# Second-layer contexts on two column tiles of TensorE, their denominators from key sums of GpSimd, and a shifted interleaving

## The chip, the cores and the metric

The kernel runs on one core of a Trainium2 chip, written by hand for its five engines: TensorE (PE, with its weight loads as PEld), VectorE (DVE), ScalarE (ACT), GpSimd (POOL) and SyncE (SP, which issues DMAs). The metric is the device time in microseconds of one execution; the time before is 462.91 us, the median of three runs (461.87 to 463.69).

## What is computed

Two layers, each of a cross attention and a feed-forward block, with batch B = 4, S = 256 rows and H = 256 columns. Only the second attention and the first feed-forward block matter for the change.

```python
x = x + tanh(g_xattn[0]) * softmax_attention(ctx, ctx, mask, value=layernorm(x))
# first feed-forward: a shared expert, and 8 dense experts of width 176, two weights a row
he = sigmoid(xb @ wg[e].T) * (xb @ wu[e].T);  de = he @ wd[e].T           # bf16
x = x + tanh(g_ffn[0]) * (x_n + shared(x_n) + sum(comb * de))             # x_n = layernorm(x)
# second attention: 16 heads over a latent kv of 64 columns, keys shared by the heads
attn  = softmax(q_r @ k_r.T)                                              # per head, 256 x 256
ctx_c = attn @ kv_rope                                                    # per head, 256 x 64
x = x + tanh(g_xattn[1]) * (ctx_c -> w_kc_kv -> Wo)
# second feed-forward: 8 experts of width 256, two of them per row, rows sorted by expert
x = x + tanh(g_ffn[1]) * moe_top2(layernorm(x))
```

## The kernel before

Each engine has its own instruction list, and the order in each is written out by hand. `run_all` (L66) is one schedule that every engine runs over its own generators: `take` advances a stage by one step, and `spread(a, n, f, m)` mixes n steps of one stage evenly with m steps of another. Semaphores order the engines among themselves; within an engine the list is the queue, so an instruction that waits holds up all that stand behind it.

The first feed-forward of a batch (`ffn0`, steps f) runs interleaved with the second attention of the batch before (`attn1`, steps a). This makes three equal-looking iterations, one for each of the first three batches of the second attention, and a last stage in which the fourth batch's attention runs beside the heads, the plan and the scatter of the second feed-forward; the expert tiles of that block follow and end the program. The steps of `ffn0` are a transpose of the normalised rows, the shared expert, J0 = 11 gate blocks (one 128-column block of gate and of up for all experts, L1200), eight groups of down products (L1232) with the weighing of their results (L1218), and the sum (DVE, L1812), followed by the layer norm of the next attention (statistics L1610 and L1613, rstd on GpSimd L737, normalising L1617).

The steps of `attn1` are:

- queries: transpose of the rows (L1125), the fused projection (L1357), copies by ScalarE (L1018, L1020) and the low parts by GpSimd (`rows_split`, L806, instructions at L804);
- maxima: for each of 16 heads scores with queries as stationary operand (L1376), a maximum on DVE (L1869); beside them the output matmuls of the batch before (L1336), whose results DVE adds in `add_output`;
- contexts: for each head transposed scores with the negative maximum added through an extra row (`scores_T`, L1396 and L1397), the exponential by ScalarE (L1037) into one of three buffers of `probs`, and two steps later `values(h)` (L1417): eight passes with the probabilities as stationary operand, 128 columns wide, against `kv`, which has 64 columns, a column of ones for the denominator, and padding. For each pair of heads DVE takes the reciprocal of the denominators out of PSUM (L1894) and writes the product to `ctxn` (L1896). For each quad of heads `turn_ctx` transposes `ctxn` back by four TensorE transposes (L1435), ScalarE copies the result twice (L1043 for the matmul operand, L1045 in full precision, in one of two buffers `full`) and GpSimd's `ctx_split` (L822) makes the low part; in the last batch DVE does (`split_ctx`, L1876) and ScalarE copies once.

In the schedule before, an iteration mixes the nine steps of the maxima with three gate blocks, then 12 heads with the other eight, then two heads with the down products. ScalarE works the gate blocks: a copy of each (L941), and for each pair the first exponential (L944), a logarithm (L934) and a second exponential (L936); DVE adds one and multiplies (L1781).

Of the kernel before, what the change touches and what calls it, by code (L numbers as in the profile page):

```python
# [17 lines left out]
P = 128  # L18
# [3 lines left out]
DC = 64  # L22
# [43 lines left out]
def run_all(attn0, fold, keys, ffn0, attn1, ffn1_head, weights, plan, tiles):  # L66
# [29 lines left out]
    for b in range(B - 1):  # L96
# [25 lines left out]
        spread(a, NP + 1, f, 3)  # L122
        spread(a, 12, f, J0 + 1 - 3)
        spread(a, 2, f, NE + 2)
# [6 lines left out]
    take(heads[0])  # L131
    take(a)
    take(before, None)
    take(a)
# [46 lines left out]
def flamingo(nc, d, out):  # L181

    ctx = ExitStack()
    with ctx:
# [22 lines left out]
        pT = probs[:, :].rearrange("p (n t s) -> p n t s", n=3, t=T)  # L207
# [22 lines left out]
        kv_all = sb("kv", [P, B * T * (DC + 1) + P - DC - 1])  # L230
        kv = kv_all[:, 0:B * T * (DC + 1)].rearrange("p (n c) -> p n c", n=B * T)
# [5 lines left out]
        rden = sb("rden", [P, 2, 2, T])  # L237
# [9 lines left out]

# [56 lines left out]
        ctxn = passing("ctxn", [P, T, NH, DC])  # L304
# [93 lines left out]
        for n in ("neg_half_set mask_f mask_sum var_eps rstd_ready "  # L398
                  "rope_step kT_ready k_hi k_split stats_done fx_ready f0_ready f2_ready f3_ready zero_set perm_set qk_sb qk_ready s0_ready "
                  "s0_masked max0 exp0 attn0_step x1_ready x2_ready x3_ready half_set w1_hi w1_lo "  # L400
                  "fT0_ready fT2_ready fT3_ready fT0_sb f2_hi f2_lo q_full cT_full fT3_sb fTb_ready su_ready gu_ready gu_sb eg_exp eg_one eg_log eg_ready he_ready "
                  "router_step router_sb router_exp th_ready hs_ready hsT_ready hsT_sb "
                  "d_ready de_sb cde_ready w_used y_sum a_fold a_sb b_fold b_sb m_fold m_hi m_lo g_fold g_hi g_lo act_const "
                  "q_ready q_hi q_split s_ready m_ready mT_ready mT_sb sT_ready p_ready pv_ready ctx_ready pv_step "
                  "cT_ready cT_hi cT_lo o_ready r1_ready chosen_ready rank_ready plan_step slots_ready table_ready wk_ready "
# [84 lines left out]
        def ctx_left(eng, n):  # L490

            eng.wait_ge(S_["cT_full" if n <= 4 * (B - 1) else "cT_lo"], n)

        def bank_v(b, pr):

            return bank[(7, 4 if b < B - 1 else 3)[pr % 2]]
# [39 lines left out]

        def bank_c(b):

            return bank[0 if b < B - 1 else 4]


# [172 lines left out]
        def _(pool):  # L714
# [70 lines left out]
            def rotate():  # L785
# [9 lines left out]
                done(pool.memset(kv[:, :, DC:DC + 1], 1.0), "rope_step")  # L795
                done(pool.memset(kv_all[:, B * T * (DC + 1):], 0.0), "rope_step")
# [25 lines left out]
            def ctx_split(b, ks):  # L822

                for k in ks:
                    pool.wait_ge(S_["cT_full"], 4 * b + k + 1)
                    less(flat(ctxs[:, 1, 2 * k:2 * k + 2]), full[(SPLITS * b + 4 + k) % 2], flat(ctxs[:, 0, 2 * k:2 * k + 2]), "cT_lo")


            X2 = {B: 0, B + 1: 1, B + 3: 2, B + 5: 3}
# [33 lines left out]
        def _(act):  # L863
# [132 lines left out]
            def attn1(b):  # L996
# [30 lines left out]
                if b == 0:  # L1027
                    act.wait_ge(S_["b_fold"], 2)
                for h in range(NH + 4):
                    if h < NH:  # L1030
                        n = NH * b + h
                        act.wait_ge(S_["sT_ready"], n + 1)
                        if n >= 3:
                            act.wait_ge(S_["pv_ready"], n - 2)
# [1058 lines left out]
```

## Time and profile before

| what | value |
|---|---|
| median of 3 runs | 462.91 us (461.87 to 463.69) |
| span of the profiled execution | 459.7 us |
| busy PE / PEld | 391.6 us (85%) / 330.2 us (72%) |
| busy DVE | 261.2 us (57%) |
| busy ACT | 248.4 us (54%) |
| busy POOL | 135.8 us (30%) |
| values (L1417) | 512 records, 67.6 us |
| exponentials (L1037) | 64, 37.5 us |

Busy times are those of one profiled execution, shorter by 3.2 us than the median of the runs. Matmul records overlap, so the sum of their lengths is more than the time that they fill; what a matmul group costs is read from its start to the start of what follows. The granted clock is 1.00 where TensorE ran at 2.4 GHz and 0.50 at 1.2 GHz.

### The profile page before, as it was taken

To read this page: it belongs to the slowest core of one execution; us is meant where nothing else is said; L and a number is where in the kernel's file an instruction comes from. 1 tells how busy PE (TensorE), PEld (TensorE's weight loads), DVE (VectorE), ACT (ScalarE), POOL (GpSimd) and SP (SyncE) were. 2 spreads that over 40 slices of the span, in tenths; PEclk is the share of its full clock that TensorE was granted. 3 is DMA by queue.
4 is the path that set the end of the run, shared out by engine and by line. 5 is a ranking of instruction groups with operands and counts; after the bars stand their busy time and mean duration, and the time that the engine had idled before them with its cause. 6 is when DMAs were issued, how large, how long until landed. Compare 5 with 4: busy or idle time off the path is not lost. (4 is left out here: it accounts for less than half of the span.)

```text
span 459.7 us, 7898 instructions
## 1 busy us (share of the span) xinstructions
PE 391.6 (85%) x2691; PEld 330.2 (72%) x2691; DVE 261.2 (57%) x732; ACT 248.4 (54%) x507; POOL 135.8 (30%) x140
## 2 busy tenths in 40 slices
PE   1659994957988988998998898877999699999996
PEld 0335682546688777988777896766899589898885
DVE  0889434347713457823539623648873258655795
ACT  1013786428189648489466698544465255554332
POOL 4724200007101137102056011243448850000650
PEclk9999996859599999999999999989999989999999
DMA  5996800192011002010011020003236433311321
GB/s 153 300 330 205 104 2 0 32 325 77 2 23 25 3 0 48 1 31 18 2 24 25 1 48 1 2 23 91 75 99 198 159 105 92 98 64 60 91 93 46
DMA packets 30743, 35.37 MB, mean 77 GB/s; under 512 B 5712, under 2 KB 25792, under 8 KB 30448
## 3 DMA queue, kind: packets, MB, share of 16 engines
q1 hardware_dynamic: 26304, 28.11, 20.3%
q0 software_dynamic: 4400, 6.75, 6.5%
q8 instruction: 22, 0.36, 0.3%
q14 instruction: 17, 0.14, 0.1%
HBM read 25.61 MB, written 7.60 MB: 72 GB/s over the span
## 5 line engine op out<-in xcount | busy, mean ns | idle before, releaser
L1417 PE MATMUL bank<-kv,probs 128*128 128x128 f32 x512 | 67.6, 275 | 5.3 <-ACT negmT L1010 4.8
L1417 PEld LDWEIGHTS bank<-kv,probs 128*128 128x128 f32 x512 | 62.5, 192 | 6.2 <-issue 6.2
L1037 ACT ACTIVATE probs<-bank 128x512 f32<-128x512 f32 x64 | 37.5, 593 | 17.3 <-PE bank L1397 17.2
L1869 DVE TENSOR_REDUCE negm<-bank 128x2 f32<-128x512 f32 x64 | 41.4, 688 | 5.1 <-PE bank L1376 4.8
L1396 PE MATMUL bank<-Qs,Kh 128*128 128x256 f32 x128 | 39.0, 326 | 0.0
L1376 PE MATMUL bank<-Kh,Qs 128*128 128x256 f32 x128 | 32.1, 346 | 7.7 <-ACT fold_d L1020 3.0
L941 ACT ACTIVATE gu_all<-bank 128x512 bf16<-128x512 f32 x44 | 25.9, 593 | 19.9 <-PE bank L1200 19.7
L752 POOL TENSOR_TENSOR W<-w_in,W 128x512 fp32r<-128x512 f32 x24 | 29.9, 1277 | 21.3 <-issue 21.3
L741 POOL TENSOR_SCALAR veps<-mv 128x2 f32<-128x2 f32 x12 | 2.7, 226 | 110.4 <-DVE mv L1613 110.4
L1357 PE MATMUL bank<-f2s,Mq 128*128 128x256 f32 x192 | 29.2, 309 | 5.1 <-DVE f2s L1853 2.6
L1397 PE MATMUL bank<-Qm,Kl 65*128 65x256 f32 x128 | 33.5, 284 | 0.0
L1555 PE MATMUL bank<-W,Qm 128*128 (+1 forms) x114 | 32.4, 421 | 0.4 <-DVE Qm L1978 0.4
L1336 PE MATMUL bank<-Go,ctxs 128*128 128x256 f32 x192 | 30.9, 282 | 1.4 <-DVE ctxs L1881 1.4
L1357 PEld LDWEIGHTS bank<-f2s,Mq 128*128 128x128 f32 x192 | 26.2, 207 | 7.8 <-DVE f2s L1853 3.8
L1376 PEld LDWEIGHTS bank<-Kh,Qs 128*128 128x128 f32 x128 | 21.8, 215 | 11.9 <-DVE negm L1869 4.8
L1097 ACT ACTIVATE gt<-bank 128x256 f32<-128x256 f32 x35 | 13.5, 385 | 31.0 <-PE bank L1555 30.9
L1894 DVE RECIPROCAL rden<-bank 128x4 f32<-128x4 f32 x32 | 5.8, 180 | 42.9 <-PE bank L1417 42.9
L1200 PE MATMUL bank<-fTb,late 128*128 128x256 bf16 x176 | 27.9, 287 | 0.5 <-ACT gu_all L941 0.5
L1232 PE MATMUL bank<-late,egh 128*128 128x256 bf16 x144 | 21.6, 286 | 7.6 <-DVE egh L1781 7.2
L1807 DVE TENSOR_SCALAR des<-des,comb 128x256 bf16<-128x256 bf16 x64 | 16.9, 311 | 19.6 <-ACT des L961 12.9
L774 POOL DMA_INDIRECT ga<-ys,slot x12 | 11.6, 966 | 54.0 <-DMA ys<-y 50.6
L1336 PEld LDWEIGHTS bank<-Go,ctxs 128*128 128x128 f32 x192 | 26.1, 188 | 1.7 <-DVE ctxs L1881 1.6
(213 smaller groups left out, 914.9 us busy)
## 6 DMA issues: line engine op xcount, KB each, us to landing
Qm<-Qs SPq DMA_DIRECT2D x32, 128.0 KB
xs<-f3A SPq DMA_DIRECT2D x1, 2432.0 KB, 9.9
Qm<-xs SPq DMA_DIRECT2D x19, 128.0 KB, 2.1
ys<-y SPq DMA_DIRECT2D x19, 128.0 KB, 2.0
w_q<-in_wq SPq DMA_DIRECT2D x2, 1024.0 KB, 17.9
w_o<-in_woT SPq DMA_DIRECT2D x1, 2048.0 KB, 10.9
w_in<-in_L_ffn_Wg SPq DMA_DIRECT2D x8, 256.0 KB, 4.8
w_in<-in_L_ffn_Wu SPq DMA_DIRECT2D x8, 256.0 KB, 3.0
```

The source lines that it names most:

```text
L752: done(pool.tensor_tensor(w1_matrix(e, m, 1), w_in[:, k % NWIN].rearrange("p (c i) -> p c i", c=IC), w1_matrix(e, m, 0).bitcast(F32), ALU. ...
L941: done(act.activation(flat(gu[:, j]), bank0(b, j)[:], ACT.Copy), "gu_sb")
L1037: done(act.activation(flat(pT[:, n % 3]), bank1(b, FILL_ST + h)[:], ACT.Exp), "p_ready")
L1200: ins = pe.matmul(bk[:, a * S:(a + 1) * S], w[:, c, j * P:(j + 1) * P], fTb[:, c], start=(c == 0), stop=(c == 1))
L1336: ins = pe.matmul(bank[4][:, t * H:(t + 1) * H], ctxs[:, pc, pr, t * P:(t + 1) * P], Go[:, pg, pr], start=(pr == 0 and k == 0), stop=(pr = ...
L1357: ins = pe.matmul(bk[:, j * S:(j + 1) * S], Mq[:, pm, c, pr * P:(pr + 1) * P], f2s[:, pf, c * S:(c + 1) * S], start=(k == 0), stop=(k == l ...
L1376: ins = pe.matmul(bk[:, t * S:(t + 1) * S], Qs[:, par, pr, t * P:(t + 1) * P], Kh[:, kb], start=True, stop=True)
L1396: pe.matmul(o, Kh[:, kt], Qs[:, par, pr], start=True, stop=False)
L1397: ins = pe.matmul(o, Kl[0:DC + 1, kt], Qm[0:DC + 1, qm_at(h)], start=False, stop=True)
L1417: ins = pe.matmul(bank_v(b, h // 2)[:, at:at + P], pT[:, n % 3, lt, t * P:(t + 1) * P], kv_all[:, frm:frm + P], start=(lt == 0), stop=(lt ...
L1555: ins = pe.matmul(bank_g(i)[:], x_of(i, px, c), weights_of(i, (2 * pw + c) * 512, 512), start=(k == 0), stop=(k == len(ps) - 1))
L1869: done(dve.tensor_reduce(negm[:, :, max_at(h)], rows(bank1(b, FILL_S + h)), AX.X, ALU.max, negate=True), "m_ready")
```

## The change

A context is no longer one stationary block of probabilities per 128 rows. `context(q, j)` keeps a 128x64 block of `kv` stationary, streams the probabilities of a head 256 wide, and puts the two heads of a pair on the two column halves of TensorE: their contexts come out transposed, on PSUM partitions 0 to 63 and 64 to 127. TensorE's transposes `turn_ctx` and the buffer `ctxn` go. The denominators are a matmul of their own, `denominators(q)`: a 128x64 block of ones against the sum over the two halves of the keys, which GpSimd forms for every head in `sum_keys`; in the last batch there is no `sum_keys`, and the two halves are accumulated on TensorE. DVE's `weigh_ctx(q)`, once for a quad, transposes the denominators in blocks of 32 by 32 out of PSUM, takes the reciprocal of one column in 32, transposes it back (broadcast), and multiplies the contexts out of PSUM into a buffer `full`; ScalarE's second copy of the contexts goes. Seven buffers of probabilities take the place of three. In the last batch the outputs are run quad by quad on two banks, their sum with x is split in halves, and some waits name other semaphores.

In the schedule the maxima run beside five gate blocks in place of three, ten heads beside the other six, and four heads beside the down products; in the last stage the first head of the second feed-forward starts behind the rest of the batch before.

The core of the diff:

```diff
-        spread(a, NP + 1, f, 3)
-        spread(a, 12, f, J0 + 1 - 3)
-        spread(a, 2, f, NE + 2)
+        spread(a, NP + 1, f, 5)
+        spread(a, 10, f, J0 + 1 - 5)
+        spread(a, 4, f, NE + 2)
...
-    take(heads[0])
     take(a)
     take(before, None)
+    take(heads[0])
...
+            def sum_keys(b, hs):
+                for n in range(NH * b + hs[0], NH * b + hs[1]):
+                    pool.wait_ge(S_["p_ready"], n + 1)
+                    if n >= 4:
+                        pool.wait_ge(S_["pv_ready"], 2 * (n // 4))
+                    done(pool.tensor_tensor(key_sums[n % 4], p_rows(n, 0), p_rows(n, 1), ALU.add), "p_sum")
...
                 if n in X2 and b:
-                    ctx_split(b - 1, (0, 1))
+                    sum_keys(b - 1, (0, 8))
+                    ctx_split(b - 1, (0,))
+                    sum_keys(b - 1, (8, 12))
+                    ctx_split(b - 1, (1,))
+                    sum_keys(b - 1, (12, 16))
...
-                        done(act.activation(flat(ctxs[:, 0, 2 * k:2 * k + 2]), bank_c(b)[:], ACT.Copy), "cT_hi")
-                        if b < B - 1:
-                            done(act.activation(wait_full(act, b, 4 + k), bank_c(b)[:], ACT.Copy), "cT_full")
+                        done(act.activation(flat(ctxs[:, 0, 2 * k:2 * k + 2]), full[(SPLITS * b + 4 + k) % 2], ACT.Copy), "cT_hi")
...
+                def context(q, j):
+                    n = NH * b + 4 * q + 2 * j
+                    pe.wait_ge(S_["p_ready"], n + 2)
...
+                    for lt in range(T):
+                        for par in range(2):
+                            ins = pe.matmul(bank_ctx(b, q)[par * DC:(par + 1) * DC, j * S:(j + 1) * S], kv[:, b * T + lt], p_rows(n + par, lt),
                                             start=(lt == 0), stop=(lt == 1))
+                def denominators(q):
+                    n = NH * b + 4 * q
+                    if b < B - 1:
+                        pe.wait_ge(S_["p_sum"], n + 4)
...
+                    for j in range(2):
+                        for lt in range(T if b == B - 1 else 1):
+                            for par in range(2):
+                                i = n + 2 * j + par
+                                ins = pe.matmul(bank_den[par * DC:(par + 1) * DC, j * S:(j + 1) * S], ones[:],
+                                                p_rows(i, lt) if b == B - 1 else key_sums[i % 4],
+                                                start=(lt == 0), stop=(lt == 1 or b < B - 1))
...
-                    if 2 <= h <= NH + 1:
-                        values(h - 2)
-                    if h >= 7 and (h - 7) % 4 == 0:
-                        turn_ctx((h - 7) // 4)
+                    if h % 4 == 3 and h < NH:
+                        done(context(h // 4, 0), "pv_ready")
+                    if h % 4 == 1 and 5 <= h <= NH + 1:
+                        context(h // 4 - 1, 1)
+                        done(denominators(h // 4 - 1), "pv_ready")
...
+                def weigh_ctx(q):
+                    dve.wait_ge(S_["pv_ready"], 2 * (4 * b + q + 1))
+                    whole = wait_full(dve, b, 4 + q)
+                    share = shares[b == B - 1]
...
+                    done(dve.transpose(whole, bank_den[:]), "den_turned")
+                    own(dve, "den_turned")
+                    done(dve.reciprocal(rden[:], whole.rearrange("p (n c) -> p n c", c=32)[:, :, 0]), "pv_step")
+                    own(dve, "pv_step")
+                    done(dve.transpose(share, rden[:, :, None].to_broadcast([P, T * S // 32, 32])), "pv_step")
+                    own(dve, "pv_step")
+                    done(dve.tensor_tensor(whole, bank_ctx(b, q)[:], share, ALU.mult), "ctx_ready")
...
-                    if h >= 3 and h % 2 and h <= NH + 1:
+                    if h >= 6 and (h - 6) % 4 == 0:
+                        weigh_ctx((h - 6) // 4)
```

## Rows read from the trace of the kernel before

**Rows 1.** Second batch by stage: from:to, length, busy of five engines, clock, DMA, GB/s

```profile
178.92:192.24 13.32, 12.02 (x98) 11.18 (x95) 12.32 (x19) 5.63 (x10) 5.87 (x5) 1.00 0.01 2
192.24:215.34 23.10, 19.98 (x174) 19.00 (x172) 8.34 (x28) 21.39 (x42) 2.21 (x3) 1.00 0.11 24
215.34:226.96 11.62, 11.02 (x85) 8.52 (x85) 4.91 (x18) 6.52 (x12) 1.28 (x1) 1.00 0.00 1
226.96:235.01 8.05, 6.92 (x58) 6.29 (x56) 5.97 (x16) 3.83 (x7) 2.48 (x3) 1.00 0.01 2
```

**Rows 2.** Timeline of ScalarE in the contexts: start, length, what

```profile
209.10 0.63 ACT L944 ACTIVATE egh<-gu_all 128x512 bf16<-128x512 bf16 x1
209.64 0.61 ACT L934 ACTIVATE ex<-egh 128x512 f32<-128x512 bf16 x1
210.28 0.63 ACT L936 ACTIVATE egh<-ex 128x512 bf16<-128x512 f32 x1
210.82 0.58 ACT L1037 ACTIVATE probs<-bank 128x512 f32<-128x512 f32 x1
211.30 0.59 ACT L941 ACTIVATE gu_all<-bank 128x512 bf16<-128x512 f32 x1
211.92 0.42 ACT L944 ACTIVATE egh<-gu_all 128x256 bf16<-128x256 bf16 x1
```

**Rows 3.** Timeline of TensorE at the first down products; brackets: idle before, and releaser

```profile
215.34 1.14 PE L1232 MATMUL bank<-late,egh 128*128 128x256 bf16 x9 [1.80 <-DVE egh L1781]
216.24 0.36 PE L1396 MATMUL bank<-Qs,Kh 128*128 128x256 f32 x1
...
216.80 1.05 PE L1417 MATMUL bank<-kv,probs 128*128 128x128 f32 x8
217.69 0.49 PE L1232 MATMUL bank<-late,egh 128*128 128x256 bf16 x3
```

**Rows 4.** Timeline of DVE and TensorE in the second meeting

```profile
227.24 0.69 DVE L1812 TENSOR_TENSOR f<-bank,f 128x512 f32<-128x512 f32 x1 [0.49 <-PE bank L1218]
...
234.27 0.69 DVE L1853 TENSOR_TENSOR f2s<-bank,f2s 128x512 fp32r<-128x512 f32 x1 [0.36 <-ACT f2s L1001]
...
231.64 0.63 PE L1125 MATMUL bank<-ident,f 128*128 128x128 f32 x4 [0.37 <-ACT fT L1045]
...
235.01 1.70 PE L1357 MATMUL bank<-f2s,Mq 128*128 128x256 f32 x12 [0.39 <-DVE f2s L1853]
```

**Rows 5.** Timeline of GpSimd at the first scatter

```profile
343.40 1.12 POOL L761 DMA_INDIRECT xs<-f3A,slot  x1 [1.15 <-DVE slot L1962]
```

**Rows 6.** Chain that ended last, behind the scatters: start, length, what

```profile
363.63 2.01 DMA Qm<-xs
```

**Rows 7.** Timeline of TensorE around a group that has a 128x64 stationary block

```profile
85.77 1.08 PE L1325 MATMUL bank<-w_o,w_kv 128*64 128x256 f32 x8
86.79 0.72 PE L1232 MATMUL bank<-late,egh 128*128 128x256 bf16 x5
```

**Rows 8.** Groups by line on DVE: shapes, count, busy us, mean ns, idle before

```profile
L1894 DVE RECIPROCAL rden<-bank 128x4 f32<-128x4 f32 x32 | 5.8, 180 | 42.9 <-PE bank L1417 42.9
...
L1896 DVE TENSOR_TENSOR ctxn<-bank,rden 128x256 f32<-128x256 f32 x32 | 13.6, 424 | 1.1
```

**Rows 9.** Timeline of TensorE in the first meeting

```profile
94.95 1.11 PE L1125 MATMUL bank<-ident,f 128*128 128x128 f32 x4 [3.26 <-DVE f L1617]
...
98.82 2.93 PE L1357 MATMUL bank<-f2s,Mq 128*128 128x256 f32 x12 [1.41 <-DVE f2s L1853]
```

**Rows 10.** The same stretch as a window, columns as in rows 1

```profile
95.00:98.80 3.80, 2.18 (x8) 1.38 (x8) 1.85 (x4) 1.20 (x2) 0.47 (x1) 0.50 1.02 298
```

**Rows 11.** A group by line on GpSimd

```profile
L797 POOL TENSOR_TENSOR f3A<-f3A 128x256 f32<-128x256 f32 x1 | 0.7, 727 | 0.0
```

**Rows 12.** Timeline of GpSimd and DVE in the third iteration

```profile
245.30 2.61 POOL L804 TENSOR_TENSOR Qs<-fT,Qs 64x512 fp32r<-64x512 f32 x2
245.35 1.24 DVE L1721 CAST comb<-comb_b 128x16 f32<-128x16 bf16 x1
```

More of the change, by code:

```diff
@@ L246, in flamingo @@
         zero = f3A[:, 0:H]
+        key_sums = [f3A[:, at:at + S] for at in (0, 256, 1024, 1280)]
+        shares = [f3A[:, 512:1024], f[:, 1].rearrange("p t h -> p (t h)")]
         NJ = 2 * NS - 1
@@ L488, in wait_full, with p_of, p_rows, values_done @@
             return full[(SPLITS * b + i) % 2]
[L490 to L496, printed above, removed]
+        def p_of(n):
+            return (probs if n % NPT < 3 else more_probs)[:, n % NPT % 3 * 512 if n % NPT < 3 else (n % NPT - 3) * 512:][:, 0:512]
+        def p_rows(n, lt):
+            return p_of(n)[:, lt * S:(lt + 1) * S]
+        def values_done(n):
+            q, i = divmod(n, 4)
+            return 2 * q + (1 if n < NH * (B - 1) and i < 2 else 2)
+        def bank_ctx(b, q):
+            return bank[((0, 4) if b < B - 1 else (2, 3))[q % 2]]
+        def bank_o(b, t):
+            return bank[4 + t][:, 0:H] if b == B - 1 else bank[4][:, t * H:(t + 1) * H]
+        bank_den = bank[7]
         def qm_at(h):
@@ L1418, in values @@
                                             start=(lt == 0), stop=(lt == 1))
[L1419 to L1429 removed]
+                    return ins
@@ L1430, in turn_ctx @@
+                def denominators(q):
+                    n = NH * b + 4 * q
+                    if b < B - 1:
+                        pe.wait_ge(S_["p_sum"], n + 4)
+                    if q:
+                        pe.wait_ge(S_["den_turned"], 4 * b + q)
                     else:
-                        pe.wait_ge(S_["hsT_sb"], 2 * (b + 2))
+                        pe.wait_ge(S_["mT_sb"], 2 * (b + 1))
                     for j in range(2):
-                        for t in range(T):
-                            pr = 2 * k + j
-                            ins = pe.transpose(bank_c(b)[:, j * S + t * P:j * S + (t + 1) * P],
-                                               flat(ctxn[:, t, 2 * pr:2 * pr + 2]), ident[:])
@@ L1450, in attn1 @@
                 if b == B - 1:
-                    for t in range(T):
-                        for pr in range(NP):
-                            output(b, t, pr)
+                    for q in range(4):
+                        for t in range(T):
+                            for pr in (2 * q, 2 * q + 1):
+                                output(b, t, pr)
                     yield
@@ L1842, in add_output @@
                 dve.wait_ge(S_["o_ready"], b + 1)
-                done(dve.scalar_tensor_tensor(x[:, b], rows(bank[4]), tgate[:, 1:2], x[:, b], ALU.mult, ALU.add), "x3_ready")
+                if b == B - 1:
+                    done(dve.scalar_tensor_tensor(x[:, b, 0], bank_o(b, 0), tgate[:, 1:2], x[:, b, 0], ALU.mult, ALU.add), "x3_half")
+                    done(dve.scalar_tensor_tensor(x[:, b, 1], bank_o(b, 1), tgate[:, 1:2], x[:, b, 1], ALU.mult, ALU.add), "x3_ready")
+                    own(dve, "x3_half")
+                else:
+                    done(dve.scalar_tensor_tensor(x[:, b], rows(bank[4]), tgate[:, 1:2], x[:, b], ALU.mult, ALU.add), "x3_ready")
                 own(dve, "x3_ready")
@@ new lines, in weigh_ctx @@
+                def weigh_ctx(q):
+                    dve.wait_ge(S_["pv_ready"], 2 * (4 * b + q + 1))
+                    whole = wait_full(dve, b, 4 + q)
+                    share = shares[b == B - 1]
+                    if q or b:
+                        own(dve, "ctx_ready")
+                    if b == 0 and q == 0:
+                        dve.wait_ge(S_["rope_step"], 5)
+                    done(dve.transpose(whole, bank_den[:]), "den_turned")
[5 more added lines that the diff above has]
+                    done(dve.tensor_tensor(whole, bank_ctx(b, q)[:], share, ALU.mult), "ctx_ready")
```

108 lines of the change are left out of this document (39 added, 69 removed).

## The prediction, made before the result was known

> **What bounds the kernel now.** I first read the busy time by stage. The second batch of the second layer (169.55 to 235.01 us) repeats to the hundredth in the third, so I cut it into five stages: queries A, maxima B, contexts with gate blocks C, down products D, and the meeting E, where both halves wait for one another [rows 1]. TensorE is busy through most of every stage, but not every stage is its own: in C ScalarE is busy 21.4 of 23.1 us and TensorE 20.0. The ScalarE timeline shows its pace: an exponential takes a slot of 0.48 us, the exponential of a gate pair 0.54, its logarithm and second exponential 0.64 and 0.54 [rows 2]. The TensorE timeline shows C's end: the down products start at 215.34 after 1.80 us of idle, released by L1781, which follows ScalarE's last gate work [rows 3]. So C belongs to ScalarE. D belongs to TensorE: its matmuls follow without gaps and DVE (4.9 us) and ScalarE (6.5) have room [rows 1]. E is a chain: sum of the down products L1812 at 227.24, statistics, rstd on GpSimd, normalising, first transposes 231.64, queries 235.01 [rows 4]. B is shared by TensorE and DVE's maxima. In the last batch the chain that ended last runs over GpSimd's scatter (from 343.40) to the load at 363.63 [rows 5, 6]; TensorE's outputs are not on it.
>
> **The change, part by part.** One execution has a span of 459.7 us; the median of the runs is 462.9, so 3.2 us lie around the span, and I carry changes of the span over one to one.
>
> *Matmuls.* A head now costs one slot of scores (0.56 us, 216.24 to 216.80) and one of values (0.89 us, to 217.69) [rows 3]. The new form (stationary 128x64, moving 256 wide, fp32, the two halves of the PSUM partitions in turn) stands in the trace as L1325: eight passes, four matmuls, take 1.02 us until the next other matmul starts, so the two column tiles do overlap [rows 7]. With about 0.1 us for the way in (an estimate) half a quad's context costs 1.1 us, and with its denominators on the key sums (eight more passes, 0.86) 2.0. A quad was 4 x 0.89 = 3.56 plus four transposes of 128 columns, 0.45 at the pace of a pass of the values (eight in 0.89), 4.0 in all; it becomes 3.1, in the last batch (denominators over both key halves) 4.0. TensorE gains about 0.9 x 12 = 11 us of work. That is not yet time.
>
> The Trainium skill (TensorEngine Tiling (Array Packing), Key Properties) says that a change of tiling mode drains TensorE, which speaks against this change: it switches in and out eight times a batch. L1325's 1.02 us are 0.13 over four steps of 0.22 [rows 3, 7], which agrees with a small loss on the way out. Without drains the sum would come out some 0.5 us lower in each D.
>
> *C, ScalarE's stage.* Two heads and two gate blocks leave it. ScalarE loses two exponentials (0.96), two gate copies of the same size (0.96), one pair's exponential (0.54) with the 0.15 that the copy ahead of it takes beyond 0.48, one inversion (1.18), and three of four context copies (1.44): the second copy of each quad goes, and the second quad's first copy moves to D. That is 5.2 us. I give back 0.4, because TensorE's fourth scores wait for the second exponential, which is queued behind an inversion: C goes from 23.1 to 18.3 us. TensorE has some 14 us of work in it: ten slots of scores (5.6), two quads (6.2) and six gate blocks (2.4). The wait of the values on the copied maxima falls too, within this. **-4.8 us in each of three batches, -14.4.**
>
> *B.* Two gate blocks come in at some 0.4 us each (four matmuls, of which nine take 0.9 us from 215.34 to 216.24 [rows 3]); one fills a wait: +0.5, **+1.5**. DVE has 1.0 us to spare there [rows 1].
>
> *D, TensorE's stage.* Before: two heads of 1.45 us and 0.6 of waits (11.02 busy of 11.62 [rows 1]). After: four slots of scores (2.24), half a context (1.1) and half with denominators (2.0), 5.3 against 3.5: +1.8 (bounds 1.3 to 2.4), **+5.4**.
>
> *The weighing on DVE.* Eight pairs of a reciprocal and a product (0.18 + 0.42 [rows 8]) a batch become four chains: transpose out of PSUM, reciprocal, transpose, product, each waiting for the one ahead. No row has a DVE transpose; the nearest is a 128x512 operation that reads PSUM, L1812's 0.69 us [rows 4]. I take 0.65 for a transpose; 0.65 + 0.18 + 0.65 + 0.69 and three waits make 2.3 us. Bounds are 1.6 (transposes at half) and 3.6 (at double).
>
> *E.* The third quad's weighing is ahead of L1812 in DVE's queue, and its denominators are TensorE's second last work before the last down sum. So L1812 starts 2.4 us after that sum instead of 0.28: +2.1. Then, between the two groups of transposes, TensorE runs the last half context with denominators, 2.0 us where one slot of values took 0.89: +1.1. The first transposes no longer wait for the full context copy, 0.37 [rows 4]: -0.35. E grows by 2.85 in the first two meetings, **+5.7**. In the third the order is also changed (the weighing before the head's normalising): between 0 and 2.3, I take +1.0, since the wait for rstd covers a part. GpSimd's rstd is now queued behind the sums of heads 12 to 15, but these end before the statistics do.
>
> *A.* The fourth quad's weighing follows L1853 on DVE, and ScalarE's context copy waits for it ahead of the query copies. L1853 ends at 234.96, the weighing 2.3 later, the copy (0.48) at 237.75; the query copies could begin when the queries end, at 236.71 [rows 4]. They come 1.05 us later: **+2.1** for two batches.
>
> *Last batch.* Its matmuls cost the same. The outputs start earlier, but the scatter ends the stage. The plan on DVE stands behind a weighing of 2.3 us in place of a pair of 0.6, less 0.4 for the earlier outputs: **+1.3**, all of it passed on by the scatter [rows 5, 6].
>
> Sum so far: -14.4 + 1.5 + 5.4 + 5.7 + 1.0 + 2.1 + 1.3 = +2.6 us.
>
> *The clock.* In E TensorE has two scores and half a context (2.2 us) and then nothing until the first transposes at about 2.4 + 4.05 = 6.45 (231.64 - 227.24 = 4.40 from L1812, less 0.35): an idle of 4.2 us. After the idle of 3.26 us before 94.95 the granted clock is 0.50, the lower level of 1.2 GHz; the first queries then take 2.93 us where they take 1.70 at 2.4 GHz [rows 4, 9, 10]. I charge 1.2 us for those and as much for the projection behind them (an estimate by the same ratio), less 0.45 that the ScalarE delay in A covers: 1.95 in two batches, **+3.9**. Bounds: 0 if the clock holds, and 8.5 if the context work of E also runs at half speed (+1.8 each) and the third meeting follows.
>
> *GpSimd's sums.* 48 additions of 128x256, 0.73 us each [rows 11, 12], ride in GpSimd's free time. While GpSimd ran L804, a cast of 16 elements took DVE 1.24 us [rows 11, 12]. I charge nothing: the gate operations have slack. High bound: two held instructions a batch on the path, 6 x 0.73 = 4.4 us. The Trainium skill (Advanced Engine Details and Errata, VectorE Performance Modes) has the rule: the second DVE port to SBUF is shared with GpSimd, and the two block each other. The cast's 1.24 us agrees; by that rule the high bound could be met, by the slack it is not.
>
> Total: +2.6 + 3.9 = +6.5 us, so 466.2 in the span and **469.4 us**.
>
> **Rivals.** (1) The clock holds through the meetings: +2.6, 465.5 us. For: the waits of 1.80 us were passed at full clock [rows 3, 1]. Against: 4.2 us is longer than the 3.26 that did not. (2) On the other side: the weighing does not lengthen the meeting. If the stall ahead of L1812 stays under some 0.3 us (weighing in a fraction of my 2.3 us, or the last down sum arriving two microseconds after the denominators), E costs only 1.1 - 0.35 in two meetings and A nothing: -14.4 + 1.5 + 5.4 + 1.5 + 1.0 + 1.3 = -3.7, no idle that drops the clock, 459.2 us. For: a DVE transpose stands in no row. Against: four dependent instructions over 512 elements. (3) TensorE's queue sets the time throughout, as its long busy time in every stage suggests [rows 1], and the 11 us come off whole: 451.9 us. Against: C's end waits for ScalarE. (4) The change doesn't do what it says: the column tiles take turns. Then each half context costs 0.86 more and each denominator too: 2.6 in D and 1.7 in E per batch, 12.9 us more, 482 us. Against: L1325's 1.02 us [rows 7].
>
> **How the numbers follow.** Forecast 0.45 (its own range 465.5 to 475), rival 1 0.18, rival 2 0.20, rival 3 0.11, rival 4 0.06. The range reaches to rival 2 below and takes the high bound of the clock and a part of the held instructions above: 459 to 477. This kernel can be told from no change from about 0.5% on (2.3 us). Faster: rival 3 and most of rival 2, 0.27. Same: the rest of rival 2, some of rival 1: 0.19. Slower: 0.54.
>
> **What would show it.** C near 18 us and ScalarE full in it; D near 13.4; from the last down sum to L1812 over 2 us; an idle of TensorE near 4 us ahead of L1125 with granted clock 0.5 behind; DVE transposes near 0.65 us; L1325-like spacing of the contexts; the scatter's first issue about a microsecond later within the last batch. I am wrong if C does not shrink (ScalarE was not its bound), if E keeps its 8.05 us, or if TensorE is dense in E.

## The result and the profile after

The changed kernel takes 474.91 us (median of 4 runs) against 462.39 before (median of 4, the three runs of the table above and one more): a ratio of 1.0257, 95% interval 1.0219 to 1.0295. It is slower, as forecast, and the time lies inside the stated range, but the loss is twice the one forecast: the profiled execution has a span of 472.3 us instead of 459.7, 12.6 more where the sum had 6.5. One run of the changed kernel, 480.62 us at a mean clock of 0.918, is a slow one and not in the ratio.

The windows of the changed kernel over its second iteration, the stages A to E in turn (D ends here with TensorE's last weighing matmul), and then over the last stage, from its first queries to the first matmul of the expert tiles; columns as in [rows 1]:

```profile
169.23:179.43 10.20, 8.87 (x60) 7.76 (x61) 5.84 (x21) 7.66 (x15) 5.63 (x5) 1.00 0.22 52
179.43:194.42 14.99, 12.79 (x105) 11.77 (x103) 13.80 (x22) 8.62 (x15) 5.85 (x5) 1.00 0.01 2
194.42:212.96 18.54, 14.58 (x117) 10.46 (x115) 8.76 (x22) 16.92 (x33) 8.79 (x13) 1.00 0.13 30
212.96:226.10 13.14, 13.14 (x99) 9.32 (x100) 6.23 (x20) 7.49 (x13) 3.39 (x4) 1.00 0.01 2
226.10:237.87 11.77, 7.00 (x42) 4.07 (x40) 8.03 (x17) 2.91 (x5) 5.05 (x7) 0.86 0.00 0
...
307.16:379.74 72.58, 62.36 (x435) 50.25 (x435) 44.30 (x123) 28.98 (x57) 37.52 (x37) 0.85 0.33 100
```

The last stage of the kernel before, in the same columns:

```profile
302.61:367.05 64.44, 54.29 (x451) 51.65 (x451) 39.29 (x121) 28.75 (x57) 37.06 (x36) 0.98 0.37 112
```

All stages of both kernels by the same cuts, in us:

| stretch | before | after | difference | forecast |
|---|---|---|---|---|
| start to the first queries | 98.82 | 100.50 | +1.68 | 0 |
| A, three iterations | 11.71, 9.37, 9.37 | 12.04, 10.20, 10.20 | +1.99 | +2.1, and 3.9 of the clock |
| B | 15.46, 13.32, 13.32 | 13.19, 14.99, 14.98 | +1.06 | +1.5 |
| C | 23.89, 23.10, 23.10 | 18.62, 18.54, 18.54 | -14.39 | -14.4 |
| D | 11.58, 11.59, 12.09 | 13.13, 13.14, 13.52 | +4.53 | +5.4 |
| E | 8.08, 8.09, 9.71 | 11.76, 11.77, 12.04 | +9.69 | +6.7 |
| last stage | 64.44 | 72.59 | +8.15 | +1.3 |
| tiles to the end | 92.61 | 92.53 | -0.08 | 0 |

Every stage from A on went the way that was forecast. The largest miss is the last stage; next come A, which did not pay the clock's 3.9 us, and E, which paid 3.0 us more than its sum.

DVE's timeline in the second meeting (start, length, what; idle before and releaser in brackets) answers to [rows 4]:

```profile
226.10 0.72 DVE L1919 STREAM_TRANSPOSE fT<-bank 128x512 f32<-128x512 f32 x1 [1.87 <-PE bank L1455]
226.85 0.25 DVE L1921 RECIPROCAL rden<-fT 128x16 f32<-128x16 f32 x1
227.14 0.71 DVE L1923 STREAM_TRANSPOSE f3A<-rden 128x512 f32<-128x512 f32 x1
227.89 0.69 DVE L1925 TENSOR_TENSOR fT<-bank,f3A 128x512 f32<-128x512 f32 x1
228.49 0.68 DVE L1833 TENSOR_TENSOR f<-bank,f 128x512 f32<-128x512 f32 x1
```

The weighing takes 2.39 us, from 226.10 to 228.49, and the sum of the down products (L1833, L1812 before) waits behind it, though its last matmul began at 225.99. TensorE's timeline of the same meeting, with the same two groups at the end of D above the first "...":

```profile
224.11 1.08 PE L1438 MATMUL bank<-more_probs,kv 128*64 128x256 f32 x8
225.02 1.03 PE L1455 MATMUL bank<-f3A,ones 128*64 128x256 f32 x8
225.99 0.39 PE L1239 MATMUL bank<-des,ident_b 128*128 128x256 bf16 x2
...
231.71 0.66 PE L1148 MATMUL bank<-ident,f 128*128 128x128 f32 x4 [3.36 <-DVE f L1638]
232.29 0.51 PE L1438 MATMUL bank<-probs,kv 128*64 128x256 f32 x1
...
233.88 1.93 PE L1455 MATMUL bank<-f3A,ones 128*64 128x256 f32 x8
235.74 0.72 PE L1148 MATMUL bank<-ident,f 128*128 128x128 f32 x4
```

At the end of D half a context takes 0.91 us and the denominators 0.97. In the meeting, after 3.36 us of idle, the same two take 1.59 and 1.86: the granted clock is at its lower level, and the second transposes start 1.57 us later for it.

### The profile page after: what moved, and what is told of

Read it like the earlier page. It is cut to its first block and busy times, and to the rows that moved or that the text cites. A ratio compares the mean times of both kernels' runs of the same rounds, so it can differ in the third digit from the quotient of the medians.

```text
span 472.3 us, 7650 instructions
## 1 busy us (share of the span) xinstructions
PE 389.9 (83%) x2531; PEld 298.3 (63%) x2531; DVE 286.0 (61%) x733; ACT 242.5 (51%) x495; POOL 170.0 (36%) x187
## 5 line engine op out<-in xcount | busy, mean ns | idle before, releaser
L1399 PE MATMUL bank<-Kh,Qs 128*128 128x256 f32 x128 | 30.3, 323 | 8.9 <-DVE negm L1895 3.5
L1380 PE MATMUL bank<-f2s,Mq 128*128 128x256 f32 x192 | 30.6, 318 | 8.2 <-DVE f2s L1879 4.2
L1380 PEld LDWEIGHTS bank<-f2s,Mq 128*128 128x128 f32 x192 | 27.4, 217 | 11.1 <-DVE f2s L1879 5.7
L1419 PEld LDWEIGHTS bank<-Qs,Kh 128*128 128x128 f32 x128 | 25.2, 197 | 13.1 <-ACT more_probs L1062 6.1
L846 POOL TENSOR_TENSOR f3A<-more_probs 128x256 f32<-128x256 f32 x27 | 19.6, 735 | 31.5 <-ACT more_probs L1062 18.9
L1438 PE MATMUL bank<-more_probs,kv 128*64 128x256 f32 x144 | 26.5, 405 | 2.5 <-ACT probs L1062 1.2
L1399 PEld LDWEIGHTS bank<-Kh,Qs 128*128 128x128 f32 x128 | 20.0, 197 | 13.5 <-DVE negm L1895 6.6
L1062 ACT ACTIVATE more_probs<-bank 128x512 f32<-128x512 f32 x36 | 20.8, 587 | 14.6 <-PE bank L1420 14.2
L984 ACT ACTIVATE des<-bank 128x512 bf16<-128x512 f32 x32 | 19.0, 599 | 17.3 <-PE bank L1253 15.4
L1221 PE MATMUL bank<-fTb,late 128*128 128x256 bf16 x176 | 26.7, 278 | 0.5 <-ACT gu_all L964 0.5
```

The lines of the kernel that those rows point to most:

```text
L1221: ins = pe.matmul(bk[:, a * S:(a + 1) * S], w[:, c, j * P:(j + 1) * P], fTb[:, c], start=(c == 0), stop=(c == 1))
L1380: ins = pe.matmul(bk[:, j * S:(j + 1) * S], Mq[:, pm, c, pr * P:(pr + 1) * P], f2s[:, pf, c * S:(c + 1) * S], start=(k == 0), stop=(k == l ...
L1399: ins = pe.matmul(bk[:, t * S:(t + 1) * S], Qs[:, par, pr, t * P:(t + 1) * P], Kh[:, kb], start=True, stop=True)
L1419: pe.matmul(o, Kh[:, kt], Qs[:, par, pr], start=True, stop=False)
L1438: ins = pe.matmul(bank_ctx(b, q)[par * DC:(par + 1) * DC, j * S:(j + 1) * S], kv[:, b * T + lt], p_rows(n + par, lt), start=(lt == 0), sto ...
```

## The experiments

**The interleaving alone.** The first question is which of the two changes loses the time. The kernel before, with only the schedule of the changed one:

```diff
-        spread(a, NP + 1, f, 3)
-        spread(a, 12, f, J0 + 1 - 3)
-        spread(a, 2, f, NE + 2)
+        spread(a, NP + 1, f, 5)
+        spread(a, 10, f, J0 + 1 - 5)
+        spread(a, 4, f, NE + 2)
...
-    take(heads[0])
     take(a)
     take(before, None)
+    take(heads[0])
```

> The kernel before with only the new interleaving (five gate blocks among the maxima, ten heads among the gate blocks, four among the down products, first head of the second feed-forward later); contexts stay as they were. Theory A: C shrinks by what leaves ScalarE apart from the context copies, to about 19.3 us, D grows by two heads of the old form to 14.4, B by 1.7, the meeting stays at 8.05: about +0.8 us per iteration, the last batch unchanged, the time near 465. Theory B has the interleaving innocent: 462. If the interleaving alone made the whole loss, it would be 475.

456.70 us, 0.9884 of before (0.9845 to 0.9924): faster than both kernels, and well below the 465 that was expected. Windows of its second iteration, B to E:

```profile
176.36:190.02 13.66, 12.77 (x105) 11.78 (x103) 12.52 (x20) 8.61 (x15) 5.88 (x5) 1.00 0.01 2
190.02:209.22 19.20, 15.67 (x137) 14.99 (x135) 7.66 (x25) 17.45 (x34) 2.42 (x3) 1.00 0.12 29
209.22:223.20 13.98, 13.97 (x111) 11.85 (x112) 4.92 (x18) 7.77 (x14) 1.28 (x1) 1.00 0.01 2
223.20:231.52 8.32, 7.17 (x60) 6.35 (x57) 7.32 (x18) 3.97 (x7) 2.44 (x3) 1.00 0.01 2
```

C and D came out as expected (19.3 and 14.4), B grew by 0.34 and not by 1.7. So 3.9 of the 4.6 us that C lost belong to the schedule, and the new contexts add 0.66 to that; D is 0.84 shorter with them. Of the 4.9 us by which the span is shorter than before, 2.2 are the clock in the first B (13.25 us at 0.87 for 15.46 at 0.62). Against the gains of the new contexts stand their costs: with the same schedule the changed kernel is 18 us slower.

**The contexts alone.** The changed kernel with the old spreads (3, 12 and 2 in place of 5, 10 and 4):

> The changed kernel with the interleaving of before put back: three gate blocks among the maxima, twelve heads among the gate blocks, two among the down products; the contexts, sums and weighing stay new. Theory A (the new contexts are cheaper for ScalarE and TensorE, but a weighing of 2.4 us at the head of DVE's queue in each meeting, and the queue ahead of the plan in the last batch, give it back): stage C goes back to about 22 us, D to about 11.3, E to about 9 because the third quad's denominators no longer stand right before the sum, and TensorE's clock holds in the meetings; an iteration is about 65.3 us in place of 68.6, the last stage stays near 72, the time near 466. Theory B (the new contexts and the sums on GpSimd slow every stage by themselves): the meetings stay at 11.6 us, and the time is 475 or more.

486.78 us, 1.0498 (1.0403 to 1.0594). Theory A's number is refuted; of theory B the number holds, 475 or more. Windows of its second iteration, C to E:

```profile
202.76:225.87 23.11, 18.15 (x141) 12.78 (x139) 10.34 (x26) 20.67 (x41) 10.13 (x15) 1.00 0.10 24
225.87:239.45 13.58, 12.66 (x84) 8.82 (x84) 4.66 (x17) 6.40 (x11) 3.35 (x4) 0.87 0.01 2
239.45:251.93 12.48, 7.97 (x43) 4.64 (x41) 7.76 (x17) 2.91 (x5) 3.67 (x5) 0.73 0.00 0
```

C is as long as before though ScalarE has less to do in it: half a context and the denominators are a block of 1.9 us on TensorE, in which no scores and no gate block come out for ScalarE; behind the first of them ScalarE waits 1.81 us, to 214.22. And the third quad's weighing is ahead of the sum here too, because DVE's queue came to it only at 239.19, after a scaling that waited 2.98 us for ScalarE. TensorE has the lower clock in parts of D (0.87) and E (0.73).

**The weighing's place in the meeting.** The third quad's weighing behind the normalising in batches 1 to 3. ScalarE's copy of it moves back with it, and the first transposes of the next rows go through another bank, so that they need not wait for it; the diff shows DVE's part:

```diff
-                    if h >= 6 and (h - 6) % 4 == 0:
-                        weigh_ctx((h - 6) // 4)
+                    late = (6, 10, 16, 18) if b < B - 1 else (6, 10, 14, 18)
+                    if h in late:
+                        weigh_ctx(late.index(h))
```

> The changed kernel with the third quad's weighing moved on DVE behind the sum, the statistics and the normalising of the meeting (batches 1 to 3; ScalarE's copy of it later too, and the first transposes of the next rows through another bank, so that they need not wait for it). Theory A: the sum starts within 0.5 us of the last down sum, E shrinks by 2.1 us for the wait and by up to 1.4 for the clock, which then has an idle time of about 1.3 us in place of 3.4 ahead of the transposes: 9.5 to 8.2 us in place of 11.65, the time about 467 to 469. Theory B: E falls by under 1 us, because the contexts between the transposes set it, and the time stays above 472.

467.00 us, 1.0127 (1.0038 to 1.0216). Window of its second meeting, and of its last stage:

```profile
222.79:232.33 9.54, 5.60 (x42) 3.42 (x41) 7.50 (x17) 2.81 (x5) 5.38 (x7) 1.00 0.00 0
...
304.39:370.88 66.49, 55.02 (x435) 44.71 (x435) 44.27 (x122) 28.57 (x57) 37.64 (x37) 0.96 0.35 109
```

Theory A holds for the first two meetings, at the weak end of its range (8.2 to 9.5): 2.23 us shorter each, at full clock. The sum now starts 0.43 us after its last matmul began, in place of 2.50. But the late weighing costs part of that again: the denominators of the fourth quad wait 0.45 us until DVE has turned the third quad's, and ScalarE's copy for the queries stands behind the copy of the third quad's contexts. The third meeting, where heads of the next block follow, became longer (13.25 us, at 0.71), and the clock took from the second A (10.95 us, at 0.84) and the third C (20.08, at 0.92) as well. What the last stage shows is more important: its instructions are those of the changed kernel, and it takes 66.49 us in place of 72.58, with a granted clock of 0.96 in place of 0.85. Where the changed kernel lost the clock, its windows and the wait there show:

```profile
331.48:334.90 3.42, 2.83 (x24) 2.57 (x22) 3.22 (x16) 0.94 (x3) 1.71 (x3) 1.00 0.47 143
334.90:348.50 13.60, 12.83 (x56) 8.69 (x56) 4.09 (x25) 3.79 (x8) 0.09 (x1) 0.50 0.08 20
...
335.67 0.58 PE L1419 MATMUL bank<-Qs,Kh 128*128 128x256 f32 x1 [1.36 <-ACT probs L1062]
```

Matmul by matmul, the two last stages part by 0.5 us in the queries, which ran longer at half speed too, and by 5.6 in this stretch; from there to the end the distance stays within 0.1 us. So six of the eight us that it had lost are the clock; 2.05 are its own.

**A wait without the contexts.** The kernel before with the new schedule, and three added products on DVE ahead of the sum:

```diff
                 dve.wait_ge(S_["w_used"], 8 * (b + 1))
+                for _ in range(3 if b else 0):
+                    done(dve.tensor_tensor(f3A[:, 1024:1536], f3A[:, 512:1024], f3A[:, 512:1024], ALU.mult), "pv_step")
+                    own(dve, "pv_step")
```

> The kernel before with the new interleaving, and with three added DVE products of 128x512 ahead of the sum of the down products in each of the three meetings, behind its wait, about 2.2 us (their results go unused). Theory A (the wait at the head of DVE's queue is what lengthened the meeting, whatever the contexts are): E grows from 8.32 by 2.2 us, and if TensorE's idle time there then exceeds some 3 us the granted clock falls to 0.50 and E reaches 11 to 12: 6.6 to 10 us in all, 463 to 467. Theory B (it is the contexts' place between the transposes): E grows by under 1 us.

466.82 us, 10.1 more than the schedule alone. D and E of the second iteration, in windows, and the added products in DVE's timeline:

```profile
210.70:226.29 15.59, 15.59 (x112) 13.24 (x112) 4.92 (x18) 7.88 (x14) 1.28 (x1) 0.89 0.01 2
226.29:236.59 10.30, 7.20 (x60) 6.35 (x57) 9.21 (x21) 3.97 (x7) 2.17 (x3) 1.00 0.01 2
...
226.94 2.13 DVE L1813 TENSOR_TENSOR f3A<-f3A 128x512 f32<-128x512 f32 x3
```

The wait of 2.13 us ahead of the sum lengthens E by 1.98: the step of the prediction, shown without any new context. But the first two meetings keep their clock (the third has 0.86), and two of the three D stages lose 1.6 us each, at 0.89, although nothing in them differs from the schedule alone (13.98 at 1.00).

**Is it idling in the meeting that brings the clock down?** The changed kernel, with its own matmuls repeated where TensorE idles:

```diff
+                        for _ in range(3 if h == NH - 1 and b < B - 1 else 0):
+                            context(h // 4, 0)
                         done(context(h // 4, 0), "pv_ready")
...
-                    for t in range(T):
+                    for t in [t for _ in range(3 if b == B - 1 and h == 2 else 1) for t in range(T)]:
```

> The changed kernel with its own matmuls repeated where TensorE waits: the first half context of the fourth quad is run four times in place of once in the first three batches (3.1 us in the idle 3.36 of the first two meetings), and the third head's transposed scores of the last batch three times (1.1 us in an idle 1.36). The results are the same, and no other instruction waits longer. Theory A' (what the last stage lost beyond 2 us, and 1.4 us of each meeting, is the granted clock at 0.50, and it falls because TensorE had idled): the meetings go from 11.77 to about 10.3 us, the last stage from 72.6 to about 66.5, the time to about 465. Rival D (the clock falls in these stretches whatever TensorE does there): the time stays within 1.5 us of 475.

473.61 us, 1.0173 (1.0103 to 1.0243). Windows of C, D and E of its second iteration:

```profile
197.36:217.47 20.11, 16.16 (x117) 11.17 (x115) 8.74 (x22) 17.10 (x33) 8.79 (x13) 0.92 0.12 27
217.47:230.60 13.13, 13.13 (x100) 9.32 (x100) 6.23 (x21) 7.51 (x13) 3.40 (x4) 1.00 0.01 2
230.60:240.73 10.13, 7.96 (x66) 5.13 (x65) 8.03 (x17) 2.91 (x5) 5.07 (x7) 1.00 0.01 2
```

The first two meetings came out as expected: 10.14 and 10.13 us, with the clock kept. The last stage too, 66.65, though it is as short in kernels whose waits there were not filled. The time did not: each C now takes 20.1 to 20.2 us in place of 18.5 to 18.6, the one shown at 0.92, the first B 15.00 in place of 13.19, and the first queries began 1.9 us later. So idling does bring the clock down in the meeting, but what was saved there was lost in other places where TensorE waits.

**The same program, shifted.** To tell whether the last stage itself brings the clock down, eight more transposes were run ahead of the first transposes of the first feed-forward; nothing else differs from the changed kernel.

```diff
+                for _ in range(4 if b == 0 else 0):
+                    for t in range(T):
+                        pe.transpose(bank[0][:, t * P:(t + 1) * P], f[:, 0, t, 0:P], ident[:])
                 transpose_f(bank[0], f[:, 0], "fT0_ready")
```

> The changed kernel with eight of TensorE's first transposes run once more at its start (about 2 us, same results), so that everything behind comes about 2 us later and nothing else differs. Theory F (where the granted clock falls to 0.50 depends on how TensorE's waits happen to lie in time, not on the instructions of that stretch): the half-clock stretches move, the last stage is near 66.5 us instead of 72.6, and stages that were 18.5 or 15.0 may be 20.1 or 16.4; the time is between 470 and 480. Rival G (the last batch's own waits bring the clock down): the last stage stays at 72.6, all other stages stay too, and the time is 2 us more, 477.

477.84 us, 1.0324 (1.0284 to 1.0364). The transposes took 1.76 us from 32.18 on, but the shared expert's first eight matmuls behind them were faster (4.07 us for 5.08), and the first queries began at 100.94, only 0.44 us later than in the changed kernel. Windows of B and C of its third iteration, which were 14.98 and 18.54 us, and of its last stage:

```profile
251.69:268.06 16.37, 14.18 (x105) 13.18 (x103) 13.97 (x22) 8.61 (x15) 5.84 (x5) 0.90 0.00 1
268.06:288.18 20.12, 16.15 (x117) 11.24 (x115) 8.74 (x22) 17.05 (x33) 8.77 (x12) 0.92 0.12 27
...
313.76:381.99 68.23, 58.30 (x435) 48.16 (x436) 44.47 (x122) 28.51 (x56) 37.63 (x37) 0.90 0.36 108
```

Theory F holds for the place: the last stage is 4.4 us shorter, and B and C of two iterations are longer by 1.4 to 1.9 each. So the same instructions can pass the last stage without most of that loss. That the shift moved the loss, and not the chance of one execution, is not shown: the four runs of the changed kernel differ too, with mean clocks of 0.918 to 0.938. The total did not get smaller. Nor did every place move: in the first two meetings of the changed kernel, of this run and of the next, TensorE idles 3.34 to 3.36 us, and the clock fell in all six (0.85 to 0.86).

**The plan's place in the last batch.** The plan taken ahead of the first quad's denominators:

```diff
-    take(a, 2)
     take(p, None)
+    take(a, 2)
```

> The changed kernel with the plan of the second feed-forward taken two steps of the last batch earlier, ahead of the second half of the first quad's contexts and its denominators on TensorE and ahead of its weighing on DVE. Theory A (the last batch's 8.1 us come from the plan queued behind them): the scatter begins some 5.5 us earlier in the last stage, until the outputs at the end of the batch bind instead, so the time falls by about 4 us, to 471. Rival C (the 8.1 us are the half clock of that stretch, which slows the outputs just as much): the time falls by under 1.5 us.

478.51 us, 1.0397 (1.0295 to 1.0499). The timelines of DVE, GpSimd and ScalarE in its last stage:

```profile
348.30 0.17 DVE L1994 CAST slot<-slot_f 128x12 uint32<-128x12 f32 x1
...
352.84 1.66 ACT L1095 ACTIVATE W<-w_in 128x512 fp32r<-128x512 f32 x3
...
353.59 4.20 POOL L762 TENSOR_TENSOR W<-w_in,W 128x512 fp32r<-128x512 f32 x3 [15.19 <-issue]
357.96 1.12 POOL L771 DMA_INDIRECT xs<-f3A,slot  x1 [0.17 <-issue]
```

The slots are ready 9.7 us before the first scatter, and the scatter is no earlier in its stage: 48.57 us from the first queries, 48.43 in the changed kernel. It stands in GpSimd's queue behind a split of weights, which by the code needs ScalarE's part of them (L1095), and that stands behind the exponentials. Theory A falls here. The last stage took 73.13 us, at a clock of 0.87, so this run does not settle what the plan's place is worth at full clock. The rest of the time is again the clock: the third B and C took 16.40 and 20.13 us.

**GpSimd's sums.** The changed kernel with the denominators over both key halves in every batch, without `sum_keys`:

```diff
-                        for lt in range(T if b == B - 1 else 1):
+                        for lt in range(T):
...
-                                                p_rows(i, lt) if b == B - 1 else key_sums[i % 4],
-                                                start=(lt == 0), stop=(lt == 1 or b < B - 1))
+                                                p_rows(i, lt),
+                                                start=(lt == 0), stop=(lt == 1))
```

> The changed kernel without GpSimd's key sums: the denominators accumulate both key halves on TensorE in every batch, as the last batch does (0.9 us more for a quad). Theory A (the sums cost nothing; DVE, ScalarE and the meeting set the stages): TensorE's 0.9 us show in D twice and in E once, at half clock nearly double, while C hides them: about 3 us more in each iteration, the time near 483. Rival E (the sums on GpSimd hold DVE's instructions or come late for the denominators): A, B and C get shorter, and the time falls below 475.

485.09 us, 1.0469 (1.0404 to 1.0535). D is 13.99 us, 0.85 more; E 13.71, 1.94 more at a clock of 0.75; A is unchanged at 10.20. B and C are longer too, 16.38 and 21.00 us at clocks of 0.90 and 0.92. The sums earn their place, and nothing shows that they hold the other engines for long. They do hold DVE now and then: where the weighing is late, a DVE operation that took 0.75 us in the changed kernel took 1.04 beside them, as GpSimd's and DVE's timelines show:

```profile
222.90 2.56 POOL L846 TENSOR_TENSOR f3A<-probs 128x256 f32<-128x256 f32 x3 [5.85 <-PE bank L1454]
...
223.83 1.04 DVE L1834 SCALAR_TENSOR_TENSOR x<-f,tgate,x 128x512 f32<-128x512 f32 x1
```

The Trainium skill (Advanced Engine Details and Errata, VectorE Performance Modes) says that VectorE's second SBUF port is shared with GpSimd, so that GpSimd's instructions and VectorE's two-port instructions block each other. The 0.29 us agree; whether this operation ran as a two-port one no run shows.

**Towards the better version.** Three more kernels: the late weighing in the first two meetings with repeated matmuls in the third meeting and the last batch; the late weighing in two meetings with seven gate blocks among the maxima; and the kernel before with that schedule.

> The changed kernel with the third quad's weighing behind the meeting's normalising in the first two meetings only, and with repeated matmuls of its own in the idle times of the third meeting and the last batch. Theory A with A': the first two meetings at about 9.5 us, the third at about 11.5 and the last stage at 66.5, the time about 461. If the clock still falls in the last stage, about 467.

> The changed kernel with the third quad's weighing behind the normalising in the first two meetings, and seven gate blocks among the maxima. If the interleaving is all that the new contexts lack, the time comes near that of the kernel before with the same interleaving (some 453 to 456). If the new contexts cost time in themselves, by the fourth quad's weighing ahead of the query copies, by the third meeting and by the last batch, it stays at 461 or more.

> The kernel before with the new interleaving carried one step further: seven gate blocks among the maxima and four among the contexts (ten heads there, four among the down products, as in the new interleaving). If B still has room beside DVE's maxima (TensorE 12.8 of 13.7 us busy) and C is ScalarE's (17.5 of 19.2): B grows by about 0.6 us, C shrinks by about 2, the time falls by some 4 us from 456.7 to 452.5. If B is full, it grows by 1.5 and C no longer shrinks as far because TensorE's own work there is 14 us and the values wait for the maxima: no change, 456 to 458.

They took 466.10 us (1.0081, 1.0038 to 1.0123), 467.94 (1.0074, 1.0016 to 1.0131) and 456.25 (0.9860, 0.9817 to 0.9903). Both kernels with the new contexts stay above before. With the old schedule, the new one and seven blocks, the kernels with the new contexts are all slower than the one with the old contexts (486.78, 474.91 and 467.94 us against 463.28, 456.70 and 456.25), the last even with the late weighing: in each schedule that was tried they cost time in themselves. With the old contexts, seven blocks only move time: in the second iteration B grows by 0.68 and C shrinks by 0.69 against five. The version that beats both kernels is the kernel before with the new schedule.

## Why the prediction was right, and where it was not

- *Matmuls.* Right: two column tiles work at once. Half a context takes 0.91 to 1.02 us (1.1 was taken) and the denominators 0.97 (0.86 was taken). Rival 4 is refuted. The Trainium skill's rule on draining (TensorEngine Tiling (Array Packing), Key Properties) agrees and is worth little here: 0.91 to 1.02 us stand against 0.89 for four steps [rows 3, 7].
- *C.* Right in size, -14.4. The three stages gave 5.27, 4.56 and 4.56 where 4.8 each was taken; 3.9 of the 4.56 come from the schedule alone. Rival 3 is refuted: TensorE's own 14.58 us do not set C.
- *B.* With the old contexts, the same two gate blocks cost 0.34; with the new ones the second and third B grow by 1.67, and TensorE has a wait there that it did not have, released by DVE's maximum:

```profile
252.41 0.50 PE L1399 MATMUL bank<-Kh,Qs 128*128 128x256 f32 x2 [1.30 <-DVE negm L1895]
```

  What was left out is DVE's way to these maxima. In the third iteration they begin 13.79 us behind the first queries, 11.62 before, while A grew by only 0.83. Of the difference, 1.14 us come over ScalarE: its context copy waits for the fourth quad's weighing, and `th`, which DVE waits for next, comes that much later. The other 1.10 are two products of 128x8 on DVE, beside GpSimd's split of the queries (before above the "...", after below):

```profile
242.19 0.36 DVE L1710 SCALAR_TENSOR_TENSOR pick<-ids,at_f,pick 128x8 f32<-128x8 f32 x2
242.52 2.64 POOL L804 TENSOR_TENSOR Qs<-fold_d,Qs 64x512 fp32r<-64x512 f32 x2 [1.13 <-ACT fold_d L1020]
...
246.19 1.46 DVE L1731 SCALAR_TENSOR_TENSOR pick<-ids,at_f,pick 128x8 f32<-128x8 f32 x2
246.20 2.64 POOL L813 TENSOR_TENSOR Qs<-fold_d,Qs 64x512 fp32r<-64x512 f32 x2 [0.82 <-ACT fold_d L1043]
251.66 3.88 DVE L1895 TENSOR_REDUCE negm<-bank 128x2 f32<-128x512 f32 x6
```

  In the kernel with the late weighing the same pair takes 0.37 us in the second iteration, where the split begins 0.77 us behind it, and 1.46 in the third, where both begin together. So held DVE instructions, for which the prediction charged nothing, cost 1.1 us in each of two iterations. It is not the key sums that hold them: without the sums the pair takes 1.46 us too. The sum of B came near only because the first B had the better clock (0.87 for 0.62).
- *D.* +1.55, +1.55 and +1.43 against +1.8: right, a little high.
- *The weighing.* 2.39 us against 2.3. A DVE transpose of 128x512 takes 0.71 to 0.72 us, from PSUM and from a broadcast in SBUF alike, against 0.65.
- *E.* Right in its mechanism: rival 2 is refuted by the 2.39 us ahead of L1833, and the added wait on DVE made the same loss without the contexts. In the first two meetings E grew by 3.68 us. The third grew by 2.33, at a clock of 0.88, where 1.0 was taken.
- *A.* +0.83 in the second and third iteration against 1.05.
- *The clock.* The fall after TensorE's idle time was forecast, and it came, after 3.36 us and not 4.2. Its price was put on the first queries. Those of the second and third iteration ran at full speed again (A has 1.00); the contexts and denominators between the transposes paid, 1.5 us. So the bound of 1.8 us for half speed in E was the better estimate, and the 1.2 for the queries and the 1.2 for the projection were not paid. A, E and the clock together came to 11.7 us where 12.7 were summed; that the two misses nearly cancel is luck.
- *Last batch.* This is the step that failed: "+1.3, all of it passed on by the scatter" against 8.15 measured. Its own cost was nearly right: at a clock of 0.96 the same stage takes 66.4 to 66.7 us in five kernels with these contexts, some 2 more than before, and their first scatter comes 42.0 to 42.3 us behind the first queries, 40.8 before. The other 6 us are TensorE at half speed, for which the sum had no term outside the meetings. The prediction looked for the clock after one long idle time; the runs show that it is lost at shorter waits too, in the last batch here and in B, C or D in other profiles.
- *The start.* +1.68 us ahead of the first queries had no term either, and needs none: the instructions are the same. Eight matmuls of the shared expert began at 39.92 in both kernels and took 3.93 us before and 5.08 after, which is 1.15 of it: in both kernels the pairs of small matmuls take 0.69 us ahead of them and 0.43 behind, so TensorE's pace rose within them, and later in the changed kernel. In the profiles of other kernels with these same instructions ahead of the first queries, these begin at 98.7 to 102.6.

What is not settled: why the clock falls at one short wait and not at the next one. In the second and third iteration of the kernel before it held through waits of 1.80 us; in the changed kernel it fell in the last stage at one of 1.36. The profiles show that these places differ from kernel to kernel with the same instructions around them, and not what decides.

## What to carry to other kernels

Split a change into its schedule and its operations before judging either: here the schedule alone wins 1.2%, and the operations lose more than that although they take work off the bounding engines. Fewer and larger steps (four chains of four DVE operations a batch in place of eight short pairs) save instructions, and here they lengthened the place where both halves of the kernel wait for one another; the longest link at the head of a queue set the meeting, not the sum of the work. Work taken off TensorE that leaves it waiting may also cost it its clock: the mean granted clock is 0.926 to 0.948 in the nine profiles with the new contexts and 0.955 to 0.965 in the four with the old. Why is not shown, but the loss shows in stages that the change did not touch.

## What the hardware showed that was not expected

The loss by the clock moved through the program and did not vanish. Repeated matmuls kept 1.00 in the first two meetings and the loss appeared at 0.92 in C; in the profile with eight added transposes, whose first queries began 0.44 us later, the last stage was 4.4 us shorter and each of four others 1.4 to 1.9 longer. The same kernel shows it from run to run: the runs of the schedule alone took 455.5 to 457.1 us at a mean granted clock of 0.965 to 0.966, and 460.6 and 460.8 at 0.951.

Two DVE products of 128x8 took 0.36 us together where a GpSimd operation began behind the first of them, and 1.46 where it began with them.
